# Finishing items of a blocked cross attention: outputs turned and projected in a bank of the turned probabilities, scores of two groups in a row

## The diff under test

- In the finishing items of kind latents, the pieces of the output are transposed into turn1 and the results of the output projection are written there. Before each, TensorE waits for both copies of the probabilities turned in this step (`pt_ready`), and it comes after the step's projection. The transposes of the next step's probabilities wait until the piece is stored (`ot_stored`).
- ScalarE first copies a piece to ot_raw, and then makes the high part from ot_raw; VectorE makes the low part from ot_raw. ot_raw lies in the memory of the low part.
- The scores of these items are computed for two groups in every second step, as in the others, and no longer wait for `ot_lo`; the wait for the last result (`x_added`) of a pair item stands behind its first scores.
- The short last item keeps its banks, with the extra copy.
- Two waits on loads (the later rows of x, and Wout) are one wait for both, and the wait for the split Wout moves to its first use.

```diff
@@ -132,6 +130,14 @@
     def query_bank(u, first):
 
         return t.turn[u % 2] if first else (t.turn[1], t.turn[1], t.proj, t.turn[1])[u]
+
+    def finish_bank(kind, u):
+
+        return t.turn[1][:] if kind else t.s_ps[FINISH_BUFFER[u]][:, 0:2, :].rearrange("p u n -> p (u n)")
+
+    def result_bank(kind, qt):
+
+        return t.turn[1][:, qt * D:(qt + 1) * D] if kind else t.s_ps[1 - qt][:, 0, :]
 
     def at_step(m, kind, prev, j):
 
...
@@ -247,18 +253,18 @@
                                          start=(kt == 0), stop=(kt == kts - 1))
                 last.then_inc(s["pv_done"], 1)
 
-            def turn_output(b, u):
-
-                bank = t.s_ps[FINISH_BUFFER[u]]
+            def turn_output(b, u, kind):
+
+                bank = finish_bank(kind, u)
                 for k in range(2):
                     for qt in range(QT):
-                        last = pe.transpose(bank[:, 0:2, :].rearrange("p u n -> p (u n)")[:, k * L + qt * P:k * L + (qt + 1) * P],
+                        last = pe.transpose(bank[:, k * L + qt * P:k * L + (qt + 1) * P],
                                             t.onorm[:, qt, (2 * u + k) * P:(2 * u + k + 1) * P], t.ident[:])
                 last.then_inc(s["o_turned"], 1)
 
-            def output_projection(b, qt):
+            def output_projection(b, qt, kind):
                 for k in range(8):
-                    last = split_product(pe, t.s_ps[1 - qt][:, 0, :], [o[:, k, qt * P:(qt + 1) * P] for o in t.ot],
+                    last = split_product(pe, result_bank(kind, qt), [o[:, k, qt * P:(qt + 1) * P] for o in t.ot],
                                          [w[:, k, :] for w in t.wout], k == 0, k == 7)
                 last.then_inc(s["out_done"], 1)
 
...
@@ -317,44 +323,48 @@
                     if kind:
                         if kind == "latents" and j % 2 == 0:
                             pe.wait_ge(s["q_ready"], 4 * b + j // 2 + 1)
-                        if finish and j in (2, 3, 5, 6):
-                            pe.wait_ge(s["ot_lo"], 4 * b - 4 + {2: 1, 3: 2, 5: 3, 6: 4}[j])
-                        if finish and j == 7:
-                            pe.wait_ge(s["x_added"], 2 * b + 1)
-                        if kind == "pair" and j == 0:
-                            pe.wait_ge(s["x_added"], 2 * b + 2)
-                        for g in [j] if finish else [j, j + 1] if j % 2 == 0 else []:
+                        for g in [j, j + 1] if j % 2 == 0 else []:
                             scores(m, g, KINDS[kind])
                     if prev is None and j == 2:
                         pe.wait_ge(s["q_ready"], 4)
                     now = at_step(m, kind, prev, j - 2)
+                    if finish and kind and j in (2, 3, 5, 6):
+                        pe.wait_ge(s["ot_stored"], 4 * b - 4 + {2: 1, 3: 2, 5: 3, 6: 4}[j])
+                    if finish and kind and j == 7:
+                        pe.wait_ge(s["x_added"], 2 * b + 1)
+                    if kind == "pair" and j == 0:
+                        pe.wait_ge(s["x_added"], 2 * b + 2)
                     if now:
                         turn_probs(*now)
-                    if finish and j in (1, 2, 4, 5):
-                        u = {1: 0, 2: 1, 4: 2, 5: 3}[j]
+                    u = {1: 0, 2: 1, 4: 2, 5: 3}.get(j)
+                    if kind is None and u is not None:
                         if u % 2 == 0:
                             pe.wait_ge(s["o_norm"], 2 * b - 2 + u // 2 + 1)
-                        if kind:
-                            pe.wait_ge(s["s_read"], 8 * m + j + 2)
-                        elif u >= 2:
-                            pe.wait_ge(s["ot_lo"], 4 * b - 2)
-                        turn_output(b, u)
-                    if finish and j == 6:
+                        if u >= 2:
+                            pe.wait_ge(s["ot_stored"], 4 * b - 2)
+                        turn_output(b, u, kind)
+                    if kind is None and j == 6:
                         pe.wait_ge(s["ot_lo"], 4 * b)
-                        if kind:
-                            pe.wait_ge(s["s_read"], 8 * m + 8)
-                        output_projection(b, 0)
-                        if kind is None:
-                            output_projection(b, 1)
-                    if finish and j == 7:
-                        pe.wait_ge(s["s_read"], 8 * m + 9)
-                        output_projection(b, 1)
+                        for qt in range(QT):
+                            output_projection(b, qt, kind)
                     if kind:
                         projections(m, b, kind, j, final)
                     if prev is None and j < 2:
                         pe.wait_ge(s["w_lo"], 6 + 2 * j)
                         pe.wait_ge(s["q_ready"], j + 1)
                         query(0, 2 + j, True)
+                    if finish and kind and (u is not None or j >= 6):
+                        turned_m, turned_g, _ = now
+                        pe.wait_ge(s["pt_ready"], 16 * turned_m + 2 * turned_g + 2)
+                        if u is not None and u % 2 == 0:
+                            pe.wait_ge(s["o_norm"], 2 * b - 2 + u // 2 + 1)
+                        if u is not None:
+                            turn_output(b, u, kind)
+                        if j == 6:
+                            pe.wait_ge(s["w_lo"], 14)
+                            pe.wait_ge(s["ot_lo"], 4 * b)
+                        if j >= 6:
+                            output_projection(b, j - 6, kind)
                     now = at_step(m, kind, prev, j - 3)
                     if now:
                         weighted_values(*now)
...
@@ -366,9 +376,6 @@
                     query(b + 1, 2, False)
                     pe.wait_ge(s["q_ready"], 4 * b + 6)
                     query(b + 1, 3, False)
-
-            def output_weights():
-                pe.wait_ge(s["w_lo"], 14)
 
             pe.wait_ge(s["ident_loaded"], 16)
             turn_tokens(0)
...
@@ -437,10 +444,12 @@
                 act.wait_ge(s["v_done"], 4 * m + u + told)
                 act.activation(value_part(u), t.proj[:].rearrange("p (h d) -> p h d", h=NG), ACT.Copy).then_inc(s["v_ready"], told)
 
-            def store_output(b, u):
+            def store_output(b, u, kind):
                 act.wait_ge(s["o_turned"], 4 * b - 4 + u + 1)
-                act.activation(t.ot[0][:, 2 * u:2 * u + 2, :].rearrange("p k n -> p (k n)"),
-                               t.s_ps[FINISH_BUFFER[u]][:, 0:2, :].rearrange("p u n -> p (u n)"), ACT.Copy).then_inc(s["ot_hi"], 1)
+                raw = t.ot_raw[:, 2 * u:2 * u + 2, :].rearrange("p k n -> p (k n)")
+                act.activation(raw, finish_bank(kind, u), ACT.Copy).then_inc(s["ot_stored"], 1)
+                act.wait_ge(s["ot_stored"], 4 * b - 4 + u + 1)
+                act.activation(t.ot[0][:, 2 * u:2 * u + 2, :].rearrange("p k n -> p (k n)"), raw, ACT.Copy).then_inc(s["ot_hi"], 1)
 
             def body(m, b, kind, prev, i, loads, final=False):
                 finish = kind is None or (kind == "latents" and prev == "half")
...
@@ -448,8 +457,9 @@
                     now = at_step(m, kind, prev, j - 2)
                     if now:
                         store_turned(*now)
-                    if finish and j in (1, 2, 4, 5):
-                        store_output(b, {1: 0, 2: 1, 4: 2, 5: 3}[j])
+                    u = {1: 0, 2: 1, 4: 2, 5: 3}.get(j) if finish else None
+                    if kind is None and u is not None:
+                        store_output(b, u, kind)
                     if kind:
                         kts = KINDS[kind]
                         if j == 0:
...
@@ -481,13 +491,15 @@
                             keys_hi(m + 1, 1, KB)
                             if kind == "half":
                                 query_hi(b + 1, 1, False)
+                        if u is not None:
+                            store_output(b, u, kind)
                         if prev is not None or j != 1:
                             softmax_part(m, j, kts)
                         if prev is None and j < 2:
                             query_hi(0, 2 + j, True)
                         if prev is None and j == 2:
                             first_deviations(slice(QT, TILES), 2)
-                            act.wait_ge(s["wout_loaded"], 16)
+                            act.wait_ge(s["rest_loaded"], 32)
                             weights_hi(range(10, 14))
                 if kind == "half" and not final:
                     query_hi(b + 1, 2, False)
...
@@ -694,13 +706,13 @@
             def output_lo(b, u):
                 dve.wait_ge(s["ot_hi"], 4 * b - 4 + u + 1)
                 out, hi = (o[:, 2 * u:2 * u + 2, :].rearrange("p k n -> p (k n)") for o in (t.ot[1], t.ot[0]))
-                dve.tensor_tensor(out, t.s_ps[FINISH_BUFFER[u]][:, 0:2, :].rearrange("p u n -> p (u n)"), hi.bitcast(F32),
-                                  ALU.subtract).then_inc(s["ot_lo"], 1)
-
```

(29 more changed lines are left out.)

## The computation

```python
q = ln_lat @ Wq
kv = jnp.concatenate([xn, ln_lat], axis=1) @ Wkv
k, v = jnp.split(kv, 2, axis=-1)
weight = jnp.einsum('bhld,bhnd->bhln', q * scale, k * scale)     # 16 heads of 64
weight = jnp.where(full_mask[:, None, None, :], weight, neg)
weight = jax.nn.softmax(weight, axis=-1)
out = jnp.einsum('bhln,bhnd->bhld', weight, v)
return out.reshape(b, l, heads * dim_head) @ Wout                # added to x
```

## Where the time went without the edit

| what | before |
|---|---|
| time, median of 3 runs | 1128.32 us (1119.39 to 1128.66) |
| the profiled execution | 1130.24 us, span 1128.4 us |
| PE busy over the span | 1037.1 us (92%) |
| DVE busy | 830.5 us (74%) |
| ACT busy | 648.0 us (57%) |
| granted TensorE clock over the span | 0.96 |
| cross stage | about 28 to 700 us of the span |

### Its profile

One profiled execution on the slowest core, in us unless ns is written; L12 is line 12 of the kernel. 1 busy time (PEld: TensorE's weight loads), 2 busy tenths in 40 slices (PEclk: granted clock), 3 DMA queues, 4 the chain that ended last, 5 costly groups with the idle time before them and its releaser, 6 DMA issues. The chain is left out here.

```text
span 1128.4 us, 25500 instructions
## 1 busy us (share of the span) xinstructions
PE 1037.1 (92%) x8616; PEld 959.5 (85%) x8617; DVE 830.5 (74%) x3048; ACT 648.0 (57%) x1504; POOL 214.4 (19%) x259
## 2 busy tenths in 40 slices
PE   3889999999999999999999995957999999999977
PEld 3789999989999989999989994846788899889876
DVE  5777787775877686787786765567988889889642
ACT  3556566654665664555664662425676776767732
POOL 0011111110111110111111112820005203263222
PEclk9999999999999999999999997868999999999997
DMA  5000000000000000000000001600001000110001
GB/s 192 21 3 11 10 1 0 11 12 3 11 2 1 11 11 3 11 1 1 12 11 3 2 2 38 181 1 0 2 2 57 1 2 20 33 44 1 2 1 38
DMA packets 29455, 21.70 MB, mean 19 GB/s; under 512 B 13652, under 2 KB 26920, under 8 KB 29352
## 3 DMA queue, kind: packets, MB, share of 16 engines
q1 hardware_dynamic: 27824, 20.22, 6.1%
q10 hardware_dynamic: 1528, 0.14, 0.1%
HBM read 19.23 MB, written 1.05 MB: 18 GB/s over the span
## 5 line engine op out<-in xcount | busy, mean ns | idle before, releaser
L246 PEld LDWEIGHTS pv_ps<-v,pt 128*128 128x128 f32 x1792 | 214.2, 191 | 7.9 <-issue 3.2
L246 PE MATMUL pv_ps<-v,pt 128*128 128x65 f32 x1792 | 214.7, 271 | 1.6 <-DVE o L682 1.6
L660 DVE CUSTOM_DVE_ANT_0 s_sb<-s_ps,pen,mstate 128x256 f32<-128x256 f32 (+1 forms) x512 | 199.7, 445 | 17.2 <-issue 12.8
L424 ACT ACTIVATE probs<-s_sb,mbias 128x256 f32<-128x256 f32 (+1 forms) x512 | 203.2, 469 | 0.0
L554 POOL TENSOR_TENSOR o<-o,alpha 128x260 f32<-128x260 f32 x128 | 83.6, 653 | 589.8 <-ACT alpha L418 589.8
L433 ACT ACTIVATE pt<-turn 128x512 f32<-128x512 f32 x128 | 76.2, 596 | 142.3 <-PE turn L233 129.8
L233 PE MATMUL turn<-ident,probs 128*128 128x128 f32 x896 | 126.9, 283 | 3.6 <-DVE ql L638 2.1
L233 PEld LDWEIGHTS turn<-ident,probs 128*128 128x128 f32 x896 | 101.1, 147 | 13.6 <-issue 2.4
L682 DVE TENSOR_TENSOR o<-o,pv_ps 128x260 f32<-128x260 f32 x128 | 54.0, 422 | 55.1 <-PE pv_ps L246 44.2
L222 PE MATMUL s_ps<-kh,qh 64*128 64x256 f32 (+1 forms) x512 | 80.0, 308 | 10.3 <-DVE ot_lo L697 4.5
L632 DVE TENSOR_TENSOR kl<-proj,kh 128x512 fp32r<-128x512 f32 (+1 forms) x64 | 41.9, 655 | 52.5 <-ACT kh L411 51.8
(11 more groups left out here) (290 smaller groups left out, 2788.0 us busy)
## 6 DMA issues: line engine op xcount, KB each, us to landing
raw<-in_ctx SPq DMA_DIRECT2D x24, 128.0 KB, 2.1
f_wqkv_raw<-in_L_ffn_wqkv SPq DMA_DIRECT2D x6, 512.0 KB, 4.2
wkv_raw<-in_L_xattn_Wkv SPq DMA_DIRECT2D x2, 1024.0 KB, 10.5
f_w_raw<-in_L_ffn_w SPq DMA_DIRECT2D x8, 256.0 KB, 5.8
f_w_raw<-in_L_ffn_w SPq DMA_DIRECT2D x2, 640.0 KB
wq_raw<-in_L_xattn_Wq SPq DMA_DIRECT2D x1, 1024.0 KB, 7.0
wout_raw<-in_L_xattn_Wout SPq DMA_DIRECT2D x1, 1024.0 KB, 15.8
f_wo_raw<-in_L_ffn_wo SPq DMA_DIRECT2D x2, 512.0 KB, 5.2
```

Source lines behind the costliest of these rows:

```text
L246: last = pe.matmul(t.pv_ps[:, u, :], t.pt[g % 2][:, u, kt, :], t.v[:, kt, h, :], start=(kt == 0), stop=(kt == kts - 1))
L424: last = act.activation(t.probs[g % 2][:, u, 0:kts * P], t.s_sb[g % 2][:, u, 0:kts * P], ACT.Exp, bias=t.mbias[:, at:at + 1], scale=0.125)
L660: last = dve.tensor_tensor_reduce(out=t.s_sb[g % 2][:, u, 0:width], in0=t.s_ps[g % 2][:, u, 0:width], in1=t.pen[:, 0:width], scale=1.0, sc ...
```

## A guess before measuring

TensorE was taken to pace the cross stage, VectorE close behind. Three items losing 6 us against 3.9 given back cost 2 us each, the short item 0.6: 1128.3 + 6 + 0.6, about 1135, stated as 1134 us, range 1122 to 1143.

## Measured

Slower: a run takes 0.67% more time than it did.

| what | before | after |
|---|---|---|
| time, median | 1125.89 us (12 runs, 1119.39 to 1131.88) | 1132.97 us (12 runs, 1127.88 to 1138.82) |
| ratio to before | | 1.0067, 95% interval 1.0038 to 1.0096 |
| the profiled execution | 1130.24 us, span 1128.4 us | 1127.88 us, span 1125.9 us |
| first finishing item, first scores to the next item's | 230.77 to 280.40: 49.63 us | 226.21 to 278.94: 52.73 us |
| second and third finishing item, in the same way | 49.56 and 49.13 us | 52.71 and 52.22 us |

The kernel became slower by 0.4 to 1.0%. The profiled execution of after is the shortest of its twelve; behind the cross stage, in code that the change does not touch, it took 425.2 us (1125.9 - 700.66) where the one of before took 433.2 us (1128.4 - 695.19). The two spans are therefore no measure of the change, and the cross stage is read by its landmarks.

What follows compares the result with a forecast made beforehand.

Steps and rivals of the forecast that it cites:

- A wait for this step's copy: Finishing items: TensorE turns a piece only after VectorE's copy, behind its maxima (2.1 us, then 0.69 us); 6 us an item.
- The walk: First finishing item stepped through with durations of before: TensorE waits 1.4, 2, 1.6 and 1 us in steps 2, 4, 5, 7.
- What is given back: Finishing items: TensorE's waits of 1.49 and 0.70 us and 1.7 us of low clock return, 3.9 us an item, about 12 us.
- The price of the low clock: Behind TensorE's wait for a score bank: granted clock 0.72 over 6.10 us costs 1.7 us an item.
- The short last item: Last item of the cross stage: one added copy costs about 0.6 us.
- The forecast sum: Whole kernel: 6 us for three finishing items plus 0.6 us for the short last item, added to 1128.3 us.
- The way to the other side: Finishing items: VectorE, no longer idle for scores, always copies in time; 12 us return, 1116 us; chance of over 1% faster 0.10.

## Looking back

### Why the prediction was right in time, and where its steps were not

The forecast was slower by a little, 1134 us; the measured median is 1132.97 us, 0.67% (0.38 to 0.96%) over the kernel before. The forecast started from 1128.32 us, the median of three runs, and the kernel before has 1125.89 us over twelve, so 5.7 us were forecast and 7.1 us measured.

**Main cause of the measured outcome.** In each of the three long finishing items TensorE waits about 4.2 us for VectorE's copy of the probabilities it has turned in the same step, since that copy stands behind four maxima (2.09 us), and the bank is now also wanted for the output. With nothing changed but the copy moved ahead of the maxima, the item shrank from 52.73 to 47.52 us and the kernel took 1114.90 us instead of 1132.97 us; the kernel before needs 49.63 us for the item. The three items lose 9.3 us, and a wait for the output weights that the same diff moved wins about 5 us, so the kernel is slower by only 0.67%.

**A wait for this step's copy, new, and larger than what is given back.** This mechanism was forecast and holds. Its size was forecast as 6 us an item (1.4 in step 2, 2 in step 4, 1.6 in step 5, 1 in step 7); measured were 0.48, 1.03, 1.37 and 0.93 us, and 0.35 us in step 6, 4.16 us in all. The walk, item by item from rows of before, let VectorE come too late: in step 2 its copy was to end 14.2 us after the item's first scores and ended after 13.8 us (239.97 us), while TensorE, forecast through its projection after 13.0 us, was through after 13.3 us (239.54 us). The walk's own two ends there (245.0 and 243.8 us) are also 1.2 us apart and not the 1.4 us that went into the sum.

**Other waits of the item.** The forecast had none. The scores of two groups now stand ahead of step 0's transposes and step 1 has none, and the piece is now turned behind the projection, so TensorE comes early to the projection of the values in step 1 and waits 1.15 us there for the low part of the keys, where before it waited 0.20 us. With one group of scores a step put back into the change it waited 0.64 us. A further 0.27 us before weighted values is new too. With about 0.7 us in steps 4 and 5, where projections start 1.23 and 1.10 us after their transposes and not 0.85 and 0.80 us as in steps without a delay, the new time is 4.16 + 0.95 + 0.27 + 0.7 = 6.1 us.

**What is given back, 3.9 us forecast.** Three things were to come back: 1.49 us of TensorE's wait for a score bank, 0.70 us of its wait at the item's end for the last result added to x, and 1.7 us for the low granted clock behind the first wait. The 1.49 us came back. Of the 0.70 us only 0.13 us did: 0.57 us of idle stayed with no releaser, so most of the wait for x stood over idle time that is there anyway. The price of the low clock was right: in the kernel before with only the wait for the output weights moved, step 2, which follows the wait for the bank, took 4.60 us at a granted clock of 1.00 and 6.18 us at 0.72, so 1.6 us. The sum is 3.2 us, and 6.1 - 3.2 = 2.9 us comes close to the 3.1 us by which the item grew (49.63 to 52.73 us); the forecast said 2 us. The clock's part does not come back in every execution: in the kernel just named, one item of three had the low clock, and the other two took 48.00 and 47.57 us. Against such an item the change costs 4.7 us.

**The step that failed: the moved wait for the output weights.** The prediction left it out. Before, TensorE waited behind the first item until the output weights were split into two parts, ahead of a loop whose first instructions need none of them. That cost 4.13 us of idle, of which 0.31 us stay without it, and 1.24 us at a granted clock of 0.50. Moved alone in the kernel before, it gave 1117.80 us, a ratio of 0.9949 (0.992 to 0.9978). Put back alone in the kernel with the change, it gave 1142.74 us, 1.0163 (1.0126 to 1.0199) against the kernel before. So the change holds a gain of about 5 us that hides about half of its loss.

**The short last item** was to cost 0.6 us for one extra copy. From its first normalisation to the last addition to x it took 20.14 us and not 19.46 us, 0.7 us more, but that agreement is luck: TensorE's waits grew by 1.6 us (0.66 to 1.32 us for weighted values, 1.41 to 2.37 us ahead of the output projection), and the projection then happened to run at a granted clock of 0.75 and not 0.65, 0.95 us shorter.

**The sum.** By landmarks of the two traces: 0.57 us late early on, 5.05 us won at the output weights, 9.3 us lost in three items, and 0.7 us lost in the short last item. That makes 5.5 us, as the cross stage shows (695.19 to 700.66 us), and lies in the interval of the ratio (4.3 to 10.8 us). The forecast sum of 6.6 us came near it by luck, because two misses cancel: 3 us too little in three items and 5 us not seen.

**The way to the other side** was that VectorE would be early enough for the copy never to be late, with 1116 us. In the change it was not. With the copy placed first it was, at 1114.90 us, but that nearness is luck as well: 12 us were to come from the items, and the items gave 6.3 us against those of before (2.1 us each), while about 5 us came from the moved wait.

The Trainium skill, Perfetto Trace Analysis, section "Matmuls", says that independent groups of matmuls should rotate through different PSUM banks, so that emptying one overlaps the next group. The change goes the other way, as a piece of the output takes the bank that the transposes of the same step have just filled. The runs agree in part: with VectorE's copy behind the maxima TensorE waited 4.16 us an item for the bank to be emptied, and the item took 52.73 us; with the copy first it waited for it no more in that same bank, and the item took 47.52 us, less than the 49.63 us of before with the output in the score banks.

### What to carry to other kernels

A bank is free when its reader has read it, and the reader's place in its own queue decides that: before a second use is put into a bank, look at what stands ahead of the copy that empties it. If an engine waits in order for another that waits for it in turn, shorten the loop where its late product starts (here one line's place was worth 5.2 us an item), and not at each place where the lateness shows. A wait that a diff moves in passing is a term of the sum like any other: look up in the trace who sat idle there.

### What the runs showed of the hardware

The granted clock behind the same wait is not the same each time. In one execution of the kernel before with only the wait for the output weights moved, TensorE was idle 1.50 us in the first finishing item and stayed at 1.00; in the second it was idle 1.49 us in the same place and fell to 0.72 over the next 6.10 us, for 1.6 us of lost time. 1.00 is the level of 2.4 GHz, and the mean of 0.72 means that part of the stretch ran at 1.2 GHz. The Trainium skill, TensorE: Matmul & The Clock Gate, section "What's actually happening", says that the chip's look at TensorE's activity runs freely and does not start with the kernel. The two stretches, 1.00 and 0.72 behind equal waits, agree with that. In the change, five waits of up to 1.37 us in an item left the granted clock at 1.00 over all three long finishing items. In the short last item, behind 2.06 us of idle, the output projection's 48 matmuls took from 7.62 us at 0.76 to 8.71 us at 0.65 in different executions.

Behind the wait for the output weights, 2.6 us pass between the end of the last split (71.8 + 0.68 = 72.5 us) and TensorE's first matmul (75.09 us), with no releaser shown, while TensorE is idle for 0.31 us in the same place when the wait is not there. No run isolates what fills these 2.6 us.
